# Second local layer's tables, split weights and first tile made inside the first feed-forward layer

### Which function is being tuned?

```python
x = x + _layernorm(attention(_layernorm(x)))
y = _layernorm(x)
for l in range(2):
    h = shift_token(y)                       # second half of the channels, one token later
    q, k, v = split(h @ wqkv[l])             # 8 heads of 64
    q, k = rotary_xpos(l2norm(q) * qs[l], l2norm(k) * ksc[l])
    y = y + local_attention(q, k, v) @ wo[l]
    h = layernorm(shift_token(y)) * lg[l] + lb[l]
    a, g = split(h @ w1[l] + b1[l])          # 341 columns each
    y = y + (a * gelu(g)) @ w2[l] + b2[l]
x = x + _layernorm(y)                        # x: 8 x 1024 x 128
```

### Which lines change?

The second layer's attention weights are loaded after the second batch's groups of the first feed-forward layer, instead of ahead of the last batch's. VectorE makes the table in 8 parts (groups 4 to 11) and the split weights in 6 (groups 6 to 11), after a group's norm and ahead of a residual. The first tile is transposed on TensorE during group 14, its q and k products stand between the `up` blocks of group 15, and its squares, rotations and sums between the gelus and gates of that group; the second tile is transposed between the last two `down`. The `down` of groups 14 and 15 write to banks 2 and 5 instead of 0 and 1, and `hcT` and `hid_tail` lie at other addresses. The second layer's lists start one slot later on TensorE, ScalarE and VectorE.

```diff
-        used[0] = 2 * DIM + 2 * GT * DIM
+        used[0] = 2 * DIM + 2 * INNER + 4 * INNER + 2 * INNER
+        hcT = part(GT * P)
         hid_tail = part(2, GT * P)
-        hcT = part(GT * P)
...
+        def down_bank(l, g):
+            return (2, 5)[g & 1] if l + 1 < DEPTH and g >= GROUPS - 2 else g & 1
...
-                for bt in range(1, BATCH - 1):
+                for bt in range(1, BATCH):
                     groups_of(bt)
-                if l + 1 < DEPTH:
-                    load_attention_weights(l + 1)
-                groups_of(BATCH - 1)
+                    if bt == 1 and l + 1 < DEPTH:
+                        sp.wait_ge(S["wo_ps"], (l + 1) * TILES)
+                        load_attention_weights(l + 1)
...
# ScalarE
-                for t in range(-2, TILES + 2):
+                for t in range(-1 if l else -2, TILES + 2):
...
+                def next_h():
+                    act.wait_ge(S["xt_ps"], (l + 1) * TILES + 1)
+                    A(hT_hi[:, 0, :], bank(0, P), ACT.Copy).then_inc(S["h_hi"], 1)
+                def next_square(s):
+                    act.wait_ge(S["ss_sum"], (l + 1) * TILES)
+                    act.wait_ge(S["k_ps" if s else "q_ps"], (l + 1) * TILES + 1)
+                    A(sq[:, s * INNER:(s + 1) * INNER], bank(s), ACT.Square).then_inc(S["k_sq" if s else "q_sq"], 1)
                 for g in range(1, GROUPS):
                     hT_evac(g)
+                    if l + 1 < DEPTH and g == GROUPS - 1:
+                        next_h()
+                        gelus(g, (0,))
+                        next_square(0)
+                        gelus(g, (1,))
+                        next_square(1)
+                        gelus(g, (2,))
+                        continue
...
# VectorE
-                for t in range(-1, TILES + 2):
+                for t in range(0 if l else -1, TILES + 2):
...
+                def next_parts(g):
+                    if g == 4:
+                        dve.wait_ge(S["wa_ld"], DMA * WA_LOADS * (l + 2))
+                    if 4 <= g < 4 + TPB:
+                        table_part(g - 4)
+                    if 6 <= g < 12:
+                        weights_part(g - 6, l + 1)
+                def last_gslot(g):
+                    gate(g, 1, 0)
+                    next_rotate(0)
+                    gate(g, 1, 1)
+                    next_rotate(1)
+                    gate(g, 1, 2)
+                    next_sumsq()
+                    group_residual(g - 1, 0)
+                    next_low(1)
                 def gslot(g, gu, first=False, after=2):
...
                         group_norm(g + 2, gu)
+                    if l + 1 < DEPTH:
+                        next_parts(g)
+                    if after == 1 and l + 1 < DEPTH:
+                        next_low(0)
                     if not first:
                         group_residual(g - 1, 1 - gu)
...
                 gslot(GROUPS - 2, 0, after=1)
                 if l + 1 < DEPTH:
-                    attention_weights_high(l + 1)
-                    rotation_tables()
-                gslot(GROUPS - 1, 1, after=0)
-                if l + 1 < DEPTH:
-                    attention_weights_low(l + 1)
+                    last_gslot(GROUPS - 1)
                 else:
+                    gslot(GROUPS - 1, 1, after=0)
...
# TensorE
-                        if t == -2:
-                            pe.wait_ge(S["stream"], 2 * l + 1)
+                    if l and t == 0:
+                        pe.wait_ge(S["c_out_free"], 2 + l * GROUPS)
...
+                def next_xt(t):
+                    pe.wait_ge(*h_loaded(l + 1, t, t))
+                    pe.wait_ge(*((S["c_hid"], NB * ((l + 1) * GROUPS - 1) + 2) if t else (S["c_out_free"], 2 + (l + 1) * GROUPS - 3)))
+                    tr(bank(6 if t else 0, P), h_in[:, t, :], ident[:]).then_inc(S["xt_ps"], 1)
+                def next_qk(n):
+                    pe.wait_ge(S["wa_lo"], l + 2)
+                    pe.wait_ge(S["h_t"], (l + 1) * TILES + 1)
+                    if n:
+                        pe.wait_ge(S["c_out_free"], 2 + (l + 1) * GROUPS - 2)
+                    c = slice(n * INNER, (n + 1) * INNER)
+                    three_passes(bank(n), hT_hi[:, 0, :], hT_lo[:, 0, :], w_qkv_hi[:, c], w_qkv_lo[:, c]).then_inc(S[("q_ps", "k_ps")[n]], 1)
-                def gslot(g, gu, last=False):
+                def gslot(g, gu):
                     up(g)
-                    if not last:
-                        turn_h(g + 1, 1 - gu)
+                    turn_h(g + 1, 1 - gu)
+                    if l + 1 < DEPTH and g == GROUPS - 2:
+                        next_xt(0)
                     down(g - 1, 1 - gu)
...
-                gslot(GROUPS - 1, 1, last=True)
+                for m in range(NB):
+                    up(GROUPS - 1, (m,))
+                    if l + 1 < DEPTH and m < 2:
+                        next_qk(m)
+                down(GROUPS - 2, 0)
+                if l + 1 < DEPTH:
+                    next_xt(1)
                 down(GROUPS - 1, 1)
```

More of the change, by code:

```diff
@@ L769, in _, with weights_part @@
             sequence_stats(1)
[L771 to L779, removed]
             def table_part(i):
                 V.tensor_tensor(tab[:, i], base[:, i], qks[:], ALU.mult).then_inc(S["tab_part"], 1)
-            def weights_part(i):
+            def weights_part(i, l=0):
                 c = slice((i % 3) * INNER, (i % 3 + 1) * INNER)
@@ L788, in weights_part @@
                 else:
-                    dve.wait_ge(S["w_part"], i - 2)
+                    dve.wait_ge(S["w_part"], 6 * l + i - 2)
                     V.tensor_tensor(w_qkv_lo[:, c], w_qkv[:, c], w_qkv_hi[:, c].bitcast(f32), ALU.subtract).then_inc(S["w_part"], 1)
@@ L794, in first_low @@
                 V.tensor_tensor(hT_lo[:, 0, :], bank(7, P), hT_hi[:, 0, :].bitcast(f32), ALU.subtract).then_inc(S["h_t"], 1)
-            def attention_weights_low(n):
-                dve.wait_ge(S["wa_hi"], n + 1)
-                V.tensor_tensor(w_qkv_lo[:], w_qkv[:], w_qkv_hi[:].bitcast(f32), ALU.subtract).then_inc(S["wa_lo"], 1)
             sequence_norm(1)
@@ L1005, in slot @@
                 def slot(t):
-                    if here(t):
+                    if here(t) and not (l and t == 0):
                         rotate(t, 0)
@@ L1009, in slot @@
                         group_stats(0, 0)
-                    if here(t + 1) and l + t + 1:
+                    if here(t + 1) and l + t + 1 and not (l and t == 0):
                         h_low(t + 1)
@@ L1075, in group_residual @@
                     yg = ys[:, bass.ds(s, GT), :]
-                    V.tensor_tensor(yg, yg, bank(gu).rearrange("p (i c) -> p i c", c=DIM), ALU.add).then_inc(S["c_out_free"], 1)
+                    V.tensor_tensor(yg, yg, bank(down_bank(l, g)).rearrange("p (i c) -> p i c", c=DIM), ALU.add).then_inc(S["c_out_free"], 1)
                 def final_stats(g):
@@ L1091, in final_aggr, with next_low, next_rotate, next_sumsq @@
                     last.then_inc(S["f_mv"], 1)
+                def next_low(t):
+                    dve.wait_ge(S["h_hi"], (l + 1) * TILES + t + 1)
+                    V.tensor_tensor(hT_lo[:, t, :], bank(6 if t else 0, P), hT_hi[:, t, :].bitcast(f32), ALU.subtract).then_inc(S["h_t"], 1)
+                def next_rotate(s):
+                    dve.wait_ge(S["k_sq" if s else "q_sq"], (l + 1) * TILES + 1)
+                    dve.wait_ge(S["k_sum" if s else "q_sum"], (l + 1) * TILES)
+                    V.tensor_tensor(terms[:, s].rearrange("p a (h d) -> p a h d", d=DH),
+                                    bank(s).rearrange("p (h d) -> p h d", d=DH).unsqueeze(1).broadcast_to([P, 2, HEADS, DH]),
+                                    tab[:, 0, s::2, :].unsqueeze(2).broadcast_to([P, 2, HEADS, DH]),
+                                    ALU.mult).then_inc(S["k_rot" if s else "q_rot"], 1)
+                def next_sumsq():
+                    G = (l + 1) * TILES
+                    dve.wait_ge(S["q_sq"], G + 1)
+                    dve.wait_ge(S["k_sq"], G + 1)
+                    dve.wait_ge(S["rr_ok"], G - 1)
+                    V.tensor_reduce(sums[:, :, 0], sq.rearrange("p (h d) -> p h d", d=DH), AX.X, ALU.add).then_inc(S["ss_sum"], 1)
+                    dve.wait_ge(S["ss_sum"], G + 1)
+                    V.tensor_reduce(ss[:, 0, :], sums[:], AX.X, ALU.max).then_inc(S["ss_ok"], 1)
+                def next_parts(g):
[14 more added lines that the diff above has]
+                    next_low(1)
                 def gslot(g, gu, first=False, after=2):
@@ L1125, in _ @@
                 dve.sem_inc(S["h_go"], 1)
+                if l + 1 < DEPTH:
+                    dve.wait_ge(S["w_part"], 6 * (l + 2))
+                    dve.wait_ge(S["tab_part"], TPB * (l + 2))
+                    dve.sem_inc(S["wa_hi"], 1)
+                    dve.sem_inc(S["wa_lo"], 1)
+                    dve.sem_inc(S["tab_ok"], 1)
                 gslot(GROUPS - 2, 0, after=1)
```

(27 more changed lines are left out.)

### What does the profiler show before the change?

The page is one execution under the profiler, slowest core; times in us unless marked ns, Lnnn a source line. Parts: engine busy times, 40 slices in busy tenths (PEclk is TensorE's granted clock), DMA queues, the critical chain, the costliest instruction groups (busy, mean ns, idle before and its releaser), DMA issues.

```text
span 1535.9 us, 44429 instructions
## 1 busy us (share of the span) xinstructions
PE 1450.4 (94%) x15904; PEld 1185.6 (77%) x15904; DVE 1331.2 (87%) x3283; ACT 1223.6 (80%) x3857; POOL 1021.5 (67%) x1013
## 2 busy tenths in 40 slices
PE   5999996999999999999889979999999999998997
PEld 3777774778888888888778857888888888876886
DVE  4787777999999999999767779999999999995776
ACT  3667664889999999999744448999999999996886
POOL 4334345888888888888422167888888888882555
PEclk9999998999999999999999989999999999999999
DMA  5100000111221222221111202221221221211132
GB/s 163 27 1 1 1 5 6 41 44 45 45 46 45 46 46 59 45 45 43 36 35 36 56 20 58 45 45 45 45 45 45 58 46 45 45 42 32 45 74 69
DMA packets 125817, 66.09 MB, mean 43 GB/s; under 512 B 89460, under 2 KB 108832, under 8 KB 125600
## 3 DMA queue, kind: packets, MB, share of 16 engines
q1 hardware_dynamic: 125600, 63.24, 17.8%
HBM read 8.92 MB, written 4.19 MB: 9 GB/s over the span
## 4 chain that ended last, share of the span: by engine, by line
DVE 40%; PE 37%; issue 14%; ACT 7%; POOL 1%; ACTq 0%; POOLq 0%; DVEq 0%
DVE wnegmax L982 11%; DVE sums L956 10%; DVE region L966 10%; PE PS L1151 7%; ACT region L598 5%; PE PS L1219 5%; PE PS L1153 5%; PE PS L1152 4%; PE PS L1408 4%; PE PS L1189 4%; DVE region L977 4%; PE PS L1204 2%; PE PS L1172 2%; DVE hT_lo L948 2%; DVE ys L1000 2%
## 5 line engine op out<-in xcount | busy, mean ns | idle before, releaser
L456 POOL TENSOR_TENSOR rr<-ss,half_neg 128x16 f32<-128x16 f32 x128 | 372.6, 2911 | 142.5 <-DVE region L977 142.3
L615 ACT ACTIVATE region<-PS,wnegmax 128x128 f32<-128x128 f32 x1024 | 366.2, 392 | 1.1 <-DVE wnegmax L982 1.1
L434 POOL TENSOR_TENSOR region<-region 128x512 f32<-128x512 f32 x256 | 323.0, 1281 | 28.9 <-DVE region L966 28.8
L966 DVE TENSOR_TENSOR region<-PS,tab 128x1024 f32<-128x1024 f32 x256 | 312.3, 1220 | 26.2 <-ACT region L598 12.3
L615 ACT ACTIVATION_READ_ACCUMULATOR region<-PS,wnegmax 128x1 f32 x1024 | 238.0, 232 | 0.0
L1151 PE MATMUL PS<-w_qkv_hi,hT_hi 128*128 128x512 f32 x384 | 178.3, 464 | 28.4 <-DVE hT_lo L948 17.0
L598 ACT ACTIVATE region<-PS 128x512 f32<-128x512 f32 x256 | 153.9, 602 | 49.5 <-PE PS L1153 49.2
L993 DVE TENSOR_TENSOR region<-region,PS 128x512 f32<-128x512 f32 x256 | 176.0, 688 | 8.8
L982 DVE TENSOR_REDUCE wnegmax<-PS 128x4 f32<-128x512 f32 x256 | 174.4, 682 | 3.8 <-PE PS L1328 3.8
L1288 PE MATMUL PS<-ident,region 128*128 128x128 f32 x1024 | 154.4, 273 | 6.8 <-DVE region L993 5.0
L630 ACT ACTIVATE region<-PS 128x512 f32<-128x512 f32 x256 | 156.2, 611 | 5.2 <-PE PS L1288 5.2
(11 more groups left out here) (137 smaller groups left out, 3252.6 us busy)
## 6 DMA issues: line engine op xcount, KB each, us to landing
region<-region SPq DMA_DIRECT2D x254, 128.0 KB, 2.3
xs<-in_L_attn_x SPq DMA_DIRECT2D x8, 512.0 KB, 4.0
region<-ys SPq DMA_DIRECT2D x128, 32.0 KB, 1.7
region<-ys SPq DMA_DIRECT2D x32, 128.0 KB
out<-ys SPq DMA_DIRECT2D x16, 256.0 KB, 2.4
region<-ys SPq DMA_DIRECT2D x128, 28.0 KB, 1.8
region<-ys SPq DMA_DIRECT2D x32, 112.0 KB
region<-ys SPq DMA_DIRECT2D x128, 3.8 KB, 2.0
```

Of the source, the lines that this page charges most:

```text
L434: return pool.tensor_tensor(halves(rsum[:, s * INNER:(s + 1) * INNER]), halves(terms[:, s, 0, :]), halves(terms[:, s, 1, :])[:, :, ::-1, : ...
L456: pool.tensor_tensor(rr[:], ss[:, t % 2, :], half_neg[:], ALU.pow).then_inc(S["rr_ok"], 1)
L615: last = A(wprob[:, r, g, :], bank(3 + r, P, g * P), ACT.Exp, bias=wnegmax[:, h:h + 1], accum_out=wrowsum[:, u, 4 * r + g:4 * r + g + 1])
L966: V.tensor_tensor(terms[:, s].rearrange("p a (h d) -> p a h d", d=DH), bank(s).rearrange("p (h d) -> p h d", d=DH).unsqueeze(1).broadcast_ ...
```

### How fast was the old version?

| | before |
|---|---|
| measured, median of 3 | 1535.65 us (1535.3 to 1537.12) |
| profiled execution: its time / its span | 1537.7 us / 1535.9 us |
| TensorE matmul (PE) busy | 1450.4 us, 94% of the span |
| VectorE (DVE) busy | 1331.2 us, 87% |
| ScalarE (ACT) busy | 1223.6 us, 80% |
| GpSimd (POOL) busy | 1021.5 us, 67% |
| mean granted TensorE clock | 0.984 |

### Did it help?

The kernel needs nearly the same time, 0.37% less.

| | before | after |
|---|---|---|
| measured, median | 1536.76 us (1535.24 to 1537.59, 9 runs) | 1530.49 us (1528.32 to 1534.51, 9 runs) |
| ratio to before, 95% interval | | 0.9963 [0.9954, 0.9973] |
| span of the profiled execution | 1535.9 us | 1530.0 us |
| TensorE busy | 1450.4 us | 1448.6 us |
| VectorE busy | 1331.2 us | 1330.8 us |

The account below looks back on a forecast made before the run. It took TensorE as the feed-forward's limit and its two idle waits as the hand-over's path. A 5.3 us gain, less 0.6 for waiting, plus 0.6 for clock, gave 1530.3 us, 8 in 10 between 1526.5 and 1533.5.

Parts of the forecast that it names:

- The waits on TensorE: At the hand-over to the second attention layer: TensorE's idle 1.22 us and 3.88 us before two tiles' products should go.
- The size: Second tile's products near 891.2 instead of 896.54, k rotation near 892.9 instead of 898.24: 5.3 us gained.
- The 0.6 us against it: In the feed-forward's last group: 0.6 us lost to TensorE waiting on the first tile's load and in-order ACT and VectorE steps.
- The 0.6 us of low clock in its favour: After the hand-over: 0.6 us gained from the low clock that the long TensorE gap had left behind.
- the sum: From feed-forward's end at 889.43 and 1.73 us of first-tile TensorE work: 5.3 us, less 0.6, plus 0.6, about 5.3 us.
- The strongest way to the other side: Feed-forward parts cost TensorE 4 to 5 us, GpSimd-paced ramp returns only 1: about 1539.5 us; slower had chance 0.07.

### Why was the prediction right, and which of its terms missed?

**The main cause.** The changed kernel took 0.9963 [0.9954, 0.9973] of the time before, 5.7 us less, because the second layer's first tile goes through its products, rotations, sums and GpSimd norm while the first feed-forward's last group still runs, so that the second attention layer's pipeline fills sooner. From the same point in group 14, the last group but one, the second tile's sums of squares came 5.61 us earlier (22.10 us instead of 27.71) and the steady slots, those from the fifth tile on, 5.68 us earlier. Two runs bound the cause. With VectorE's table and split weights taken away from the hand-over, but the first tile left behind the feed-forward, the ratio was 1.0 [0.9991, 1.001], and TensorE's waits stayed at 1.22 and 3.88 us. With the first tile's products left inside the last group, but its rotations and sums put behind the residual, the ratio was 0.9996 [0.9987, 1.0006].

**The waits on TensorE.** The prediction read the path from TensorE's idle time, 1.22 us before the first tile's products and 3.88 us before the second's, and said both would go. They went: the second tile's products started at 889.48 us right behind the last down product. This step held.

**The size.** It took 1.73 us for TensorE's work on the first tile moved into the feed-forward and found 5.3 us. In the changed trace, group 15's first block to the second tile's products took 11.02 us (878.46 to 889.48), where group 15's own products took 9.63 us before (879.80 to 889.43): 1.39 us were moved in. The 1.73 us counted the second tile's transposition at its full 0.27 us, while between the last two `down` it held TensorE for 0.12 us (886.77 to 886.89). The gain up to the second tile's sums was 5.61 us, 0.3 us more.

**The 0.6 us against it.** The prediction set this aside for TensorE waiting on the first tile's load and on the ordered steps of the last group. It was over-sized: the 1.39 us are about the first tile's six passes of products themselves (879.94 to 880.62 and 882.03 to 882.72 on the timeline, 1.37 us), so next to nothing was waited for.

**The 0.6 us of low clock in its favour.** This is the term that was poorly known. The granted clock of 890 to 920 us was 0.83 before and 0.89 in the first trace of the changed kernel, yet the lead grew only from 5.61 us at the second tile to 5.68 at the fifth: 0.07 us. A second trace of the same kernel had a clock of 1.00 there, and the lead grew to 7.84 us. So the term is anything from 0 to over 2 us, by the run. The two terms of 0.6 us cancelled in the sum, and neither was measured at 0.6: that 5.3 us came this near to 5.7 is in part luck. Over all timed runs the mean span was 1529.0 us at a mean clock of 0.9869 after (9 runs) and 1534.96 us at 0.9854 before (31 runs): with half speed as the lower level, 40.1 and 44.8 us at that level. A straight line through 80 runs of six kernels, each with its own offset, gives 0.23 us of time for each of those us (0.17 to 0.33 within single kernels). By that estimate 1.1 of the 6.0 us between the means would be clock and 4.9 us the order of work. No trace of the kernel before without a fall of the clock was taken, so how the 5.7 us split stays an estimate.

**What the sum left out.** It followed TensorE's second products and VectorE's k rotation, and not GpSimd's norm of the first tile, which releases that tile's k transposition; GpSimd's norms stood only in its way to the other side, as what paces the start of the layer. The run with only the first tile's rotations and sums put back behind the residual showed that this chain binds as well: the second tile's sums were 1.45 us late, but TensorE idled 4.43 us for GpSimd and the steady slots lagged by 3.58 us. Following the second tile's products and k rotation alone, one would have forecast a lag of about 1.4 us there. The sum was right for this change because it advanced both chains: the norm's release by 6.6 us (8.05 us, from 899.33 to 891.28, less the 1.45 us by which the changed kernel's trace was ahead at group 14 already) and the second tile's products by 5.6. With only the second tile's transposition put back behind the last down product, the sums of the second tile came 1.15 and 1.16 us later in two traces, and the ratio was 0.9977 [0.9965, 0.9988]. Its fifth tile came 4.26 and 1.84 us later than in the changed kernel's first trace, at granted clocks of 0.77 and 0.89 from 890 to 920 us; how much of that beyond 1.2 us is the clock is not settled.

**The strongest way to the other side.** The prediction's main rival said that the parts of table and weights, ahead of each group's residual, could reach TensorE in the feed-forward. They did not: from group 2 to group 14 the low parts took 88.63 us after and 89.00 before, with VectorE's busy time up from 14.95 to 16.95 us of 20. But the danger was real. With the same work in one piece of 5 us in group 13 the gates of group 14 stood behind it, TensorE waited 2.64 us for them, and the ratio was 0.9987 [0.9976, 0.9997]. The Trainium skill, page "PSUM — Partial Sum Buffer", section "Engine vs sequencer instructions", says that the queues of ScalarE, VectorE and GpSimd are strict first-in, first-out; by that rule the piece holds up whatever stands behind it, and the trace agrees: the gates of group 14 ran from 876.39 us, behind the piece that had begun at 871.05.

### What carries over to other kernels?

When two stages meet, start the second stage's first item inside the first stage's last one, and follow every chain that the fill needs: here TensorE's second products and GpSimd's first norm were within a few us of each other, and with the first tile's sums left behind the residual nothing clear of the noise was left of the 5.7 us (ratio 0.9996 [0.9987, 1.0006]). Work that is off the path at the hand-over gives nothing by being moved, but it may have to be moved, in pieces smaller than the idle time of each round, to make room for what is on the path: here at most 1.1 us of parts in a group cost nothing that the trace shows, and 5 us in one piece made TensorE wait 2.64 us. Compare traces by intervals from a common event just ahead of the change, as absolute times of unchanged stages differed by up to 3.6 us here, more than half of what the change is worth.

### What did the runs show of the hardware?

The same list of instructions gave different granted clocks in the same stretch: 0.89 and 1.00 in two traces of the changed kernel, 0.77 and 0.89 in two of the one with the late transposition. The two second traces are of other executions, and that of the late transposition is from another chip than its first; within its ten timed runs on one chip the mean granted clock ranged from 0.982 to 0.991 as well. The levels are 1.2 and 2.4 GHz. The fall was not tied to a long wait alone. In the kernel before it came behind TensorE's 3.88 us of idle time: 0.50, the lower level, from 898 to 904 us. In the first trace of the changed kernel it came in 894 to 898 us, with no idle time over 0.8 us on TensorE's records from 890 us up to it (the granted clock is the last number but two):

```profile
894.00:896.00 2.00, 1.33 (x5) 0.93 (x6) 1.73 (x3) 0.49 (x2) 1.46 (x1) 0.61 0.15 33
896.00:898.00 2.00, 2.00 (x6) 1.58 (x6) 0.00 (x0) 0.67 (x2) 1.92 (x2) 0.54 0.04 8
```

In the second trace TensorE had the same idle times of 0.15, 0.78 and 0.74 us ahead of that place, and the clock stayed at 1.00.

The Trainium skill, page "TensorE: Matmul & The Clock Gate", section "What's actually happening", says that the number of matmuls run at the lower rate at a kernel's start differs from run to run of the same kernel. No run here shows a kernel's start apart; in the middle of a kernel the traces show the like: 0.89 and 1.00 for the same stretch of the same kernel, whose nine runs took 1528.32 to 1534.51 us.
